# Projecting all groups in one stretch ahead of the first product

**Profiler page.** How to read it: one execution, slowest core, us unless ns; L and a number is a source line. 1 busy time by engine, 2 the same in 40 slices (tenths; PEclk the granted TensorE clock), 3 DMA queues, 4 the chain that set the end, 5 groups by cost and what they waited for, 6 DMA issues and landing times.

```text
span 1222.7 us, 42039 instructions
## 1 busy us (share of the span) xinstructions
PE 1142.3 (93%) x18308; PEld 919.1 (75%) x18308; DVE 1051.6 (86%) x1035; ACT 920.8 (75%) x1345; POOL 457.7 (37%) x495
## 2 busy tenths in 40 slices
PE   5878787878899999999999999999999999999993
PEld 4556565656688888888888888888888888888882
DVE  4767767676999999999999999999999999999996
ACT  3657565656788888888888888888888888888881
POOL 1422323232280018005303504506226172666896
PEclk8899898989999999999999999999999999999997
DMA  9354545454698888888888888888888888888861
GB/s 281 104 173 139 173 141 171 142 171 142 227 286 263 256 256 267 261 249 267 261 254 258 268 259 249 277 250 254 270 251 270 253 271 255 261 266 257 268 195 36
DMA packets 147416, 279.74 MB, mean 229 GB/s; under 512 B 5472, under 2 KB 15328, under 8 KB 147232
## 3 DMA queue, kind: packets, MB, share of 16 engines
q1 hardware_dynamic: 145040, 273.43, 73.2%
q0 software_dynamic: 1040, 3.41, 0.7%
q10 hardware_dynamic: 1152, 0.20, 0.1%
HBM read 272.83 MB, written 4.19 MB: 227 GB/s over the span
## 4 chain that ended last, share of the span: by engine, by line
PE 72%; DVE 1%; issue 0%; POOL 0%; ACTq 0%; ACT 0%; DVEq 0%
PE pt_ps L664 16%; PE adj_t L629 8%; PE sc L612 8%; PE sc L609 8%; PE sc L608 8%; PE acc_j L636 4%; PE acc_i L636 4%; PE acc_j L637 4%; PE acc_j L635 4%; PE acc_i L637 4%; PE acc_i L635 4%; DVE res L550 0%; DVE f_b L539 0%; DVE p_i L449 0%; POOL f_b L317 0%
## 5 line engine op out<-in xcount | busy, mean ns | idle before, releaser
L442 DVE TENSOR_TENSOR f_b<-f_b 128x1024 f16<-128x1024 f32 x272 | 389.1, 1430 | 1.6 <-ACT f_b L357 1.6
L352 ACT ACTIVATE f_b<-sc 128x512 f32<-128x512 f32 x544 | 324.9, 598 | 82.3 <-PE sc L612 67.7
L366 ACT COPY p_t<-pt_ps 128x512 f32<-128x512 f32 x480 | 257.9, 589 | 143.4 <-PE pt_ps L664 143.2
L449 DVE SCALAR_TENSOR_TENSOR p_i<-adj_t,f_b 128x1024 f32<-128x1024 bf16 x272 | 330.4, 1215 | 1.8 <-DVE f_b L442 1.7
L357 ACT ACTIVATE f_b<-f_b,cols 128x1024 f32<-128x1024 f32 x272 | 313.7, 1153 | 8.9
L460 DVE SCALAR_TENSOR_TENSOR p_j<-ring,f_b 128x1024 f32<-128x1024 f32 x240 | 299.1, 1246 | 0.0
L664 PE MATMUL pt_ps<-ident_f,p_j 128*128 128x128 f32 x1920 | 256.6, 277 | 0.0
L608 PE MATMUL sc<-xt 128*128 128x512 f16 x544 | 211.3, 388 | 13.6 <-DVE xt L417 12.8
L609 PE MATMUL sc<-xt 128*128 128x512 f16 x544 | 211.2, 388 | 0.0
L612 PE MATMUL sc<-xt 128*128 128x512 f16 x544 | 210.6, 387 | 0.0
L664 PEld LDWEIGHTS pt_ps<-ident_f,p_j 128*128 128x128 f32 x1920 | 206.0, 141 | 0.2
(11 more groups left out here) (105 smaller groups left out, 1679.2 us busy)
## 6 DMA issues: line engine op xcount, KB each, us to landing
ring<-in_adj_dram SPq DMA_DIRECT2D x256, 1024.0 KB, 5.5
res<-in_x_dram SPq DMA_DIRECT2D x8, 512.0 KB, 7.5
out_dram<-res POOLq DMA_DIRECT2D x13, 256.0 KB, 3.9
out_dram<-res SPq DMA_DIRECT2D x1, 768.0 KB, 4.1
wt<-in_L_gnn_Wt_dram ACTq DMA_DIRECT2D x1, 64.0 KB, 6.3
w<-in_L_gnn_W_dram ACTq DMA_DIRECT2D x2, 32.0 KB, 6.4
b<-in_L_gnn_b_dram ACTq DMA_DIRECT2D x2, 32.0 KB, 6.0
cols<-in_L_gnn_gamma_dram ACTq DMA_DIRECT2D x1, 0.5 KB, 2.9
```

The costliest lines, as they stand in the source:

```text
L352: nc.scalar.activation(f_b[:, u % NF, h * GW:(h + 1) * GW], sc[sc_no[("s", u, h)] % NSC][:, :], ACT.Tanh, scale=0.5 / (HS * HS)).then_inc( ...
L442: tt(f.bitcast(F16)[:, 0::2], f, f.bitcast(BF16)[:, 1::2], ALU.subtract).then_inc(split_done, 1)
L449: stt(out=p_i[:, u % 2, :], in0=adj_t[:, :], scalar=0.0, in1=f_b[:, u % NF, :], op0=ALU.is_gt, op1=ALU.mult).then_inc(masked_i, 1)
```

**Old kernel.**

| what | value |
|---|---|
| profiled execution, time | 1224.49 us |
| its span | 1222.7 us |
| TensorE / VectorE / ScalarE / GpSimd busy | 93% / 86% / 75% / 37% |
| granted TensorE clock, mean | 0.973 |
| TensorE busy in 100 to 300 us; granted clock | 169.2 of 200 us; 0.90 to 0.93 |
| TensorE busy in 360 to 800 us; granted clock | 440 of 440 us; 1.00 |
| adding the bias, both halves of one group (L428) | 681 ns on VectorE |
| the lower word of g, one group (L435) | 468 ns on VectorE |
| DMA, 100 to 300 us / 360 to 800 us | 148 to 169 GB/s / 258 to 261 GB/s |

**Computes.**

```python
Hn   = (x - mean(x, 0)) * rsqrt(var(x, 0) + 1e-5) * gamma + beta
Hx   = Hn @ Wt + bt
e    = sigmoid(Hx @ Hx.T)                       # 8192 x 8192, symmetric
Am   = where(adj > 0, e, -9e15);  Am[i, i] = 1.0
Aw   = softmax(Am, axis=1)
out1 = leaky_relu(Hn @ W1 + b1)                 # first 64 columns
out2 = leaky_relu(Aw @ (Hn @ W2 + b2))          # last 64 columns
out  = layernorm(x + concatenate([out1, out2], axis=-1))
```

**Modification.** All 16 groups are projected in one stretch ahead of the first product, each kind in its own pair of banks. The scores of units 0, 1 and 2 are made inside this stretch, after groups 6, 9 and 12. The bias is added in two instructions: the input of the second half goes to `gf` (two groups), that of the first half into the place in `acc_s` that later holds the group's sums, so the first copy of sums into it waits for GpSimd's `out1_made`. The banks of the scores turn among themselves alone.

```diff
+    EARLY = {6: 0, 9: 1, 12: 2}
-    def projected(k):
-        i = k // 4 + 2
-        return i if k >= 0 and k % 4 == 0 and i < NG else None
-        og = sb("og", [P, GB, 2 * DH], F32)
+        gf = sb("gf", [P, 2, GB, DH], F32)
-        hx_bank = {0: pt_ps[0], 1: pt_ps[1]}
-        g_bank = {0: acc_i, 1: acc_j}
+        hx_bank = [pt_ps[i % 2] for i in range(NG)]
+        g_bank = [(acc_i, acc_j)[i % 2] for i in range(NG)]
...
             def first_half(i):
-                pool.wait_ge(og_made, i + 1)
-                h1 = og[:, :, 0:DH]
+                pool.wait_ge(h1_made, i + 1)
+                h1 = acc_s[:, i * GB:(i + 1) * GB, 0:DH]
...
 # ScalarE
-            upper_hx(0)
-            upper_g(0)
-            upper_hx(1)
-            for u in range(LAG):
-                tanh(u)
-                expo(u)
+            for i in range(NG):
+                upper_hx(i)
+                if i:
+                    upper_g(i - 1)
+                if i in EARLY:
+                    tanh(EARLY[i])
+                    expo(EARLY[i])
+            upper_g(NG - 1)
             for k in range(U + 1):
-                i = projected(k - 1)
-                if i is not None:
-                    upper_hx(i)
...
 # VectorE
-            def bias_g(i):
+            def bias_both(i):
                 dve.wait_ge(og_ready, i + 1)
-                if i:
-                    dve.wait_ge(out1_made, i)
-                    dve.wait_ge(ghi_made, i)
-                    dve.wait_ge(glo_made, i)
-                tt(og[:, :, :], g_bank[i][:, :].rearrange("p (b n) -> p b n", b=GB), bias, ALU.add
-                   ).then_inc(og_made, 1)
+                if i >= 2:
+                    dve.wait_ge(ghi_made, i - 1)
+                    dve.wait_ge(glo_made, i - 1)
+                tt(gf[:, i % 2, :, :], ps[:, :, DH:2 * DH], bias[:, :, DH:2 * DH].to_broadcast([P, GB, DH]), ALU.add
+                   ).then_inc(gf_made, 1)
+                tt(acc_s[:, i * GB:(i + 1) * GB, 0:DH], ps[:, :, 0:DH], bias[:, :, 0:DH].to_broadcast([P, GB, DH]), ALU.add
+                   ).then_inc(h1_made, 1)
...
             def flush_column(v, u):
                     dve.wait_ge(prod_i_done, u + 1)
+                    dve.wait_ge(out1_made, j + 1)
...
+            for i in range(NG):
+                lower_hx(i)
+                bias_both(i)
+                if i:
+                    lower_g(i - 1)
+            lower_g(NG - 1)
             split(0)
             for k in range(U + 1):
-                i = projected(k - 1)
-                if i is not None:
-                    lower_hx(i)
                 if k + 1 < U:
                     split(k + 1)
-                if i is not None:
-                    bias_g(i)
...
 # TensorE
+            def project(i):
                 if i >= 2:
-                    bank_free(("h", i))
+                    pe.wait_ge(lo_made, i - 1)
                 mm(hx_bank[i][:, :], wt_a[:, :], xt[:, i * GW:(i + 1) * GW], start=True, stop=True
                    ).then_inc(hx_ready, 1)
...
+                if i >= 2:
+                    pe.wait_ge(gf_made, i - 1)
+                    pe.wait_ge(h1_made, i - 1)
                 for b in range(GB):
                     c = i * GW + b * P
                     m = mm(g_bank[i][:, b * P:(b + 1) * P], xt[:, c:c + P], w12_a[:, :], start=True, stop=True)
...
-            for u in range(LAG):
-                make_scores(u)
+            for i in range(NG):
+                project(i)
+                if i in EARLY:
+                    make_scores(EARLY[i])
             transpose_adj(0)
             for k in range(U + 1):
...
-                i = projected(k)
-                if i is not None:
-                    project_hx(i)
-                    project_g(i)
```

More of the change, by code:

```diff
@@ L146, in gnn_kernel @@
         hx_ready, hi_made, lo_made = sem("hx_ready"), sem("hi_made"), sem("lo_made")
-        og_ready, og_made, ghi_made, glo_made, leak_step, out1_made = (
-            sem("og_ready"), sem("og_made"), sem("ghi_made"), sem("glo_made"), sem("leak_step"), sem("out1_made"))
+        og_ready, h1_made, gf_made, ghi_made, glo_made, leak_step, out1_made = (
+            sem("og_ready"), sem("h1_made"), sem("gf_made"), sem("ghi_made"), sem("glo_made"), sem("leak_step"),
+            sem("out1_made"))
         adj_loaded = [[sem(f"adj_loaded{s}_{h}") for h in range(2)] for s in range(RING)]
@@ L185, in row_complete @@
             return flush_no[("i", i)] + 1 if i < NG - 1 else flush_no[("j", NV - 1)] + 1
[L188 to L197, removed]
         @block.sync
@@ L340, in upper_g @@
             def upper_g(i):
-                act.wait_ge(og_made, i + 1)
-                nc.scalar.mul(g[:, i * GB:(i + 1) * GB, 0:DH], og[:, :, DH:2 * DH], GS).then_inc(ghi_made, 1)
+                act.wait_ge(gf_made, i + 1)
+                nc.scalar.mul(g[:, i * GB:(i + 1) * GB, 0:DH], gf[:, i % 2, :, :], GS).then_inc(ghi_made, 1)
             def tanh(u):
@@ L351, in tanh @@
                         act.wait_ge(masked_i, v + 1)
-                    nc.scalar.activation(f_b[:, u % NF, h * GW:(h + 1) * GW], sc[sc_no[("s", u, h)] % NSC][:, :], ACT.Tanh,
+                    nc.scalar.activation(f_b[:, u % NF, h * GW:(h + 1) * GW], sc[(2 * u + h) % NSC][:, :], ACT.Tanh,
                                          scale=0.5 / (HS * HS)).then_inc(tanh_done, 1)
@@ L382, in _ @@
                     expo(k + LAG)
-                if k == 0:
-                    upper_g(1)
-                if i is not None:
-                    upper_g(i)
         @block.vector
@@ L418, in lower_hx @@
                     in1=hx[:, 2 * i * GW:(2 * i + 1) * GW], op0=ALU.add, op1=ALU.subtract).then_inc(lo_made, 1)
-            def bias_g(i):
+            def bias_both(i):
                 dve.wait_ge(og_ready, i + 1)
-                if i:
-                    dve.wait_ge(out1_made, i)
-                    dve.wait_ge(ghi_made, i)
-                    dve.wait_ge(glo_made, i)
-                bias = b12[:, :].rearrange("p (o n) -> p o n", o=1).to_broadcast([P, GB, 2 * DH])
-                tt(og[:, :, :], g_bank[i][:, :].rearrange("p (b n) -> p b n", b=GB), bias, ALU.add
-                   ).then_inc(og_made, 1)
+                ps = g_bank[i][:, :].rearrange("p (b n) -> p b n", b=GB)
+                bias = b12[:, :].rearrange("p (o n) -> p o n", o=1)
+                if i >= 2:
[5 more added lines that the diff above has]
+                   ).then_inc(h1_made, 1)
             def lower_g(i):
-                dve.wait_ge(og_made, i + 1)
+                dve.wait_ge(gf_made, i + 1)
                 dve.wait_ge(ghi_made, i + 1)
                 b = slice(i * GB, (i + 1) * GB)
-                stt(out=g[:, b, DH + 1:GC], in0=og[:, :, DH:2 * DH], scalar=GS, in1=g[:, b, 0:DH],
+                stt(out=g[:, b, DH + 1:GC], in0=gf[:, i % 2, :, :], scalar=GS, in1=g[:, b, 0:DH],
                     op0=ALU.mult, op1=ALU.subtract).then_inc(glo_made, 1)
@@ L471, in flush_row @@
                 if i == 0:
+                    dve.wait_ge(out1_made, 1)
                     nc.vector.tensor_copy(group(i), sums(acc_i)).then_inc(flushed, 1)
@@ L506, in _ @@
                     mask_j(k)
[L507 to L511, removed]
                 if k - 1 in COL_END:
@@ L569, in _ @@
             mm(acc_i[:, 2 * DH:2 * DH + 1], wt[:, :], bn_b, start=True, stop=True).then_inc(bias_ready, 1)
[L571 to L584, removed]
+            def project(i):
                 if i >= 2:
-                    bank_free(("h", i))
+                    pe.wait_ge(lo_made, i - 1)
                 mm(hx_bank[i][:, :], wt_a[:, :], xt[:, i * GW:(i + 1) * GW], start=True, stop=True
                    ).then_inc(hx_ready, 1)
-            def project_g(i):
+                if i == 0:
+                    pe.wait_ge(bn_step, 10)
                 if i >= 2:
-                    bank_free(("g", i))
+                    pe.wait_ge(gf_made, i - 1)
+                    pe.wait_ge(h1_made, i - 1)
                 for b in range(GB):
@@ L600, in make_scores @@
                 hi, lo = 2 * gi * GW, (2 * gi + 1) * GW
-                if u == 0 or gi == 0 and gj:
-                    pe.wait_ge(lo_made, gj + 1)
+                if u <= LAG:
+                    pe.wait_ge(lo_made, NG if u == LAG else gj + 1)
                 for h in range(2):
-                    bank_free(("s", u, h))
+                    q = 2 * u + h
+                    if q >= NSC:
+                        pe.wait_ge(tanh_done, q - NSC + 1)
                     c = (2 * t + h) * P
                     j_hi, j_lo = (hx[:, (2 * gj + w) * GW + c:(2 * gj + w) * GW + c + P] for w in range(2))
-                    o = sc[sc_no[("s", u, h)] % NSC]
+                    o = sc[q % NSC]
                     mm(o[:, :], j_hi, hx[:, hi:hi + GW], start=True, stop=False)
@@ L641, in product_i @@
                 pe.wait_ge(masked_i, u + 1)
-                if gi == 0 and gj and t == 0:
```

(3 more changed lines are left out.)

**Outcome.** New time over old: 0.9472, so faster.

The changed kernel took 1160.01 us (median; 1158.97 to 1160.27), against 1224.28 us for the kernel before on the same chip: a ratio of 0.9472, 95% interval 0.9456 to 0.9489. The forecast was 1169 us, with 1154 to 1190 us as its range.

A forecast was written before the change was run, and what follows sets the result against it. The prediction took the loop to be bound by a handover between engines, with VectorE waiting for the lower half of hx: 1224.5 - 92 (loop) + 37 (stretch ahead) = about 1170 us; predicted 1169 us, range 1154 to 1190 us.

The forecast's parts named there:

- That the wait of VectorE for ScalarE sets the pace: In the loop's 14 projections, VectorE idles ahead of the lower half of hx: 76.8 us, 5.5 us a time.
- That the first 62 units, which had taken 300.8 us, would take 209 us without the projections: In the loop, 62 units at 13.49 us per four last 209 us instead of 300.8, which removes 92 us.
- That the stretch ahead would put off the first masking by 37 us: Before the loop, projections at about 2.2 us a group, early scores and tail put the first masking near 76 us.
- The scores of the three early units: In the stretch ahead, three early units of scores were to add some 5 us before the first masking.
- The tail: After the last projection, the way through ScalarE, VectorE and the first splits to the first masking: some 8 us.
- That moving the work ahead is no saving in itself: Projections moved ahead of the loop still cost: the 37 us delay comes on the path in full, as no masking overlaps.
- That the loads keep up: In the loop, the adjacency loads were expected to keep up, as the ring is full when the loop begins.
- The slow side: Serial stretch at low clock, some 6 us a group; with a load-bound loop, 60 us back, 1230 us; slower: 0.03.
- The bank rival: Follow-up's rival, loop before: projections take two of three score banks; reordering VectorE stays within 10 us of 1224; no chance given.

**Why the prediction was right, and where its sum was off.**

The main cause: of the 64.3 us that the change took off, most had been lost not to the projections' work but to its place in the engines' orders. The input of the lower half of hx came through TensorE and ScalarE, and VectorE stood at it with ready work behind it, 5.9 us in a typical group of 20.36 us; after that TensorE stood for the masking held back. With all projections left in the loop and only VectorE's order changed, so that the ready splits and masking go first, the kernel took 1178.9 us instead of 1223.7: 44.8 us less, with no work moved ahead. Below, this is the reordered kernel. TensorE's clock is in that figure: a group of four units gained 3.7 us, of which about 1.1 us is the low clock that went with the waits (an estimate, from one group before at the full clock, 19.27 us, beside the usual 20.36 us).

- *That the wait of VectorE for ScalarE sets the pace* was right. The prediction took it from the idle time ahead of the instruction (76.8 us over 14); the reordered kernel shows it, with 0.79 us of idle time left each time and 16.64 us a group.

- *That the first 62 units, which had taken 300.8 us, would take 209 us without the projections* (four that held none took 13.49 us) was right: 207.5 us. A piece of the same loop that already lacked the thing to be removed gave the price to within 2 us; it took in the low clock and TensorE's standing as well, which VectorE's idle time alone, 76.8 us against the 93.3 us that left the loop, does not.

- *That the stretch ahead would put off the first masking by 37 us* was the term that was off; it cost 29.0 us, and 8 us is nearly all of the miss between 1169 and 1160 us. The prediction added TensorE's two durations (1.02 + 1.05 us) and rounded up to 2.2 us a group, 33 us for 15. Those matmuls overlap: by TensorE's timeline of the changed kernel they start 0.86 and 0.89 us apart, 1.75 us in a group without a gap.

```profile
29.70 1.75 PE L551 MATMUL pt_ps<-xt,wt_a 128*128 128x512 f32 x2
...
57.64 1.05 PE L560 MATMUL acc_j<-w_a,xt 128*128 128x128 f32 x8
58.53 1.02 PE L551 MATMUL pt_ps<-xt,wt_a 128*128 128x512 f32 x2
59.39 1.05 PE L560 MATMUL acc_i<-w_a,xt 128*128 128x128 f32 x8
...
61.27 1.05 PE L560 MATMUL acc_j<-w_a,xt 128*128 128x128 f32 x8
62.16 0.61 PE L596 MATMUL adj_t<-ident_bf,ring 128*128 128x128 bf16 x8
```

  From the second projection (29.70 us) to the end of the last (62.16 us, where the next matmuls start) 32.5 us passed. The scores of the three early units took 4.1 us of them, where 5 were allowed, so the 15 projections took 28.3 us, 1.89 us each in the mean; the first of them took 2.49 us, as the granted clock was still 0.50 up to 31 us. That is 4.7 of the 8 us. The Trainium skill, "Trainium Kernel Development and Optimization", section Performance Expectations, says that matmul busy time is a bad metric for the distance to roofline "because matmuls are pipelined"; this trace agrees that they overlap, 1.02 us of duration against 0.86 us from start to start. The tail gave most of the rest: the first masking began 5.45 us after the last projection, where 8 us were allowed.

- *That moving the work ahead is no saving in itself* is borne out by its price on both sides. The 14 projections' matmuls, put back alone into the changed kernel's loop, cost 25.6 us; the stretch ahead put off the first masking by 29.0 us. The two nearly cancel. Of the 93.3 us that left the loop, some 26 us is work that came back in the stretch, and the other 68 us is waiting, with the low clock that went with it.

- *That the loads keep up* was right: 223 to 253 GB/s in the new loop from 80 to 270 us, where neither TensorE nor VectorE waited for a load.

- *The slow side* (a serial stretch at the low clock, 6 us a group) did not come; from 30 to 63 us TensorE was busy 32.6 of 33 us at a granted clock of 0.98. What would have brought much of it on is the single buffer: with both bias sums put into one, and GpSimd's additions moved into the stretch with it, each group waits 2.7 us for GpSimd and takes 4.44 us, TensorE's clock there is 0.83, and the kernel took 1195.6 us in its one execution. So keeping the first half's input in the place of the sums is worth 35.6 us of this change: with one buffer the stretch ahead would have been slower than the loop with VectorE's order mended (1178.9 us).

- *The bank rival*: that the loop was slow because a projection takes two of the three score banks in turn. The Trainium skill, same page, section Best Practices, says that consistent bubbles can mean that SBUF or PSUM ran out. Here most of the bubble was order: the reordered kernel keeps the three banks and the turn through them, and TensorE waits 0.91 us a group for the projection's bank, as before. The rival's part is thus about 0.9 us of the 7 us by which a group with a projection was longer; it is read from the wait, and no run took that wait away alone.

What stays open: between the reordered kernel and the changed one 18.9 us are left. The reordered one's 16.64 us a group are the changed kernel's 13.4, the matmuls' 1.8, the 0.9 for the bank, and 0.5 that no run here tells apart; what VectorE's and ScalarE's part of the projections costs in the loop can be no more than these 0.5 us, if the other terms add up as they stand. The 3.2 us over 14 groups make 45 us, and the stretch ahead takes 28.3 us of that back (the first masking at 67.61 us against 39.35), which leaves 17 of the 18.9 us.

**What to carry to other kernels.**

Before work is moved out of a loop, look at what stands behind its consumer in that engine's order: letting ready work go first, with no change to the work, gave 44.8 us here, where moving the work gave 64.3. A wait is priced by how long the pacing engine stands after it, not by how long the waiting engine does: 2.5 us of wait cost 1.4 us. When a handover becomes a back-to-back stretch, check every single buffer in it, as one that the loop had hidden (GpSimd's 3.5 us per group, 4.44 with the handover) becomes the pace.

**What was not expected of the hardware.**

The same standing of TensorE was not always followed by the low clock. The kernel before ran its usual group at a mean granted clock of 0.92, and a closer look at the group from 287 us on shows where that comes from (span of each window, then busy time of TensorE, its weight loads, VectorE, ScalarE and GpSimd, granted clock, DMA share, GB/s):

```profile
289.00:290.00 1.00, 0.00 (x0) 0.00 (x0) 1.00 (x3) 0.97 (x2) 0.26 (x1) 1.00 1.05 401
...
293.00:294.00 1.00, 1.00 (x4) 0.35 (x3) 1.00 (x2) 0.43 (x1) 0.92 (x2) 0.50 0.00 0
...
310.00:311.00 1.00, 0.00 (x0) 0.00 (x0) 1.00 (x1) 1.00 (x2) 0.92 (x1) 1.00 0.99 375
...
313.00:314.00 1.00, 1.00 (x7) 0.33 (x4) 1.00 (x2) 0.60 (x1) 0.92 (x2) 1.00 0.00 0
```

TensorE stood 0.91 us and then 2.19 us, up to 290.9 us; between 292 and 296 us its clock was at 0.50, the lower of its two levels (1.2 GHz instead of 2.4), while it was busy, and then full again. After 307.4 us it stood the same 0.91 and 2.17 us, and the clock stayed at 1.00, as it did in the group from 85.59 us (0.91 and 2.18 us). What tells these groups apart, no run here shows. With VectorE's order alone changed, TensorE stood 0.91 us at a time, 1.05 us in a group, and the clock was 1.00 throughout from 80 to 260 us; in the stretch with one buffer it was busy 43.5 of 70 us and the mean was 0.83. In the loop before, a group at 1.00 took 19.27 us and one at 0.92 took 20.36 us.
